# Two-layer attention on eight cores: scores and maxima on 64-row halves of the matrix array

## The chip, the cores and the metric

The kernel runs on all 8 cores of one Trainium2 chip, one image of the batch on each, with no exchange between them. The metric is the time of the slowest core in microseconds (us). In the text PE is TensorE, DVE is VectorE, ACT is ScalarE, POOL is GpSimd and SP is SyncE, whose queue issues most of the transfers.

## The reference, cut to what matters

Two layers run one after the other, each a group norm, an attention with 8 heads of 64 channels over 1024 positions, and an output projection with a residual. For one image (C = 512, T = 1024) a layer is

```
h = group_norm(x) * gamma + beta              # 32 groups
q, k, v = Wq h + bq, Wk h + bk, Wv h + bv     # 8 heads of 64 channels
attn = softmax(q^T k / 8)                     # 1024 x 1024 for each head
o = attn v                                    # per head
x = x + Wo o + bo
```

## The kernel before, in words

**Tiles.** A core holds x as 4 tiles of 128 channels x 1024 positions (`x_res`). T is cut into 2 halves of 512 and into 8 tiles of 128. Every factor of a projection is split into a high and a low part (`w_hi`, `w_lo`, `h_hi`, `h_lo`), so that a product is three matmuls (`three`, called in `project`, L983 is its matmul). PSUM has 8 banks of 128 x 512: three for scores, three for all other work, two (O0, O1) for the outputs of the heads.

**Attention of head h.** Scores are made transposed, keys on the partitions: for each key tile j (a step, 8 to a head) `scores` fills two banks, one for each half of the queries, with two matmuls each. The first (L1155) has 128 rows: the low and high part of k, stacked, against the high part of q, twice. The second (L1160) has 65 rows: the high part of k and a row of ones, against the low part of q and a row that holds minus each query's maximum. ACT takes the exponential of each bank into `probs` (L692). `values` (L1170) multiplies v with `probs` in plain fp32: for each key tile one matmul for each half of the queries, on the two 64-column halves of the array, into one bank. It is called for two key tiles at every second step (`VALUES_AT`).

**The maxima** of head h+1 are made while head h runs: for each tile of 128 queries and each half of the keys one 128-row matmul into a bank (kind "max" of `fill`, L1052; 16 in a head), reduced on DVE (L756). After 8 of them L764 folds them into a column, and four small matmuls (kind "mrow", L1058) turn that into a row, which ACT writes to `q_lm` (L651).

**The denominators.** DVE adds the first two tiles of `probs` (L884), POOL the other six (L565), "den" (L1070) sums over the partitions with a matmul of ones, ACT copies the result to `dens`, DVE inverts it in two pieces (L891), and SP spreads it over the partitions with eight transfers (L463). `normalize` (L905) multiplies the head's output bank with it, and `o_high` (L679) and `o_low` (L912) split each pair of heads for the output projection.

**q and k** of the next pair of heads are projected in the odd heads, each bank drained by ACT (L623, then copies L631 and L633) and DVE (L748).

**Order.** Each engine runs its own list in the order of the program, and semaphores tie the lists together. The lists of strings EVEN_STEPS, ODD_STEPS and LAST_STEPS say at which step of a head PE issues what; each other item takes the next of the three work banks in turn, and `claim` makes PE wait until what stood in a bank has been taken out. DVE walks through the same steps; ADD_AT, RECIP_AT and NORMALIZE_AT say at which step it adds, inverts and normalizes. Before, the head just past is normalized at step 4 or 5 of the next one. `values` of head h claims its output bank from the `normalize` of head h-2.

Of the kernel before, what the change touches and what calls it, by code (L numbers as in the profile page):

```python
# [15 lines left out]
F32 = mybir.dt.float32  # L16
F32R = mybir.dt.float32r
ALU = mybir.AluOpType
# [36 lines left out]
PROBS = 5  # L55


STACK = [0, 2, 0, 1, 0, 2, 0, 1]


S0, S1, S2, W0, W1, W2, O0, O1 = range(8)
SCORE_BANKS, WORK_BANKS, OUT_BANKS = [S0, S1, S2], [W0, W1, W2], [O0, O1]
# [4 lines left out]
SUMMED_BANK = {("k", 0, 0): W2, ("q", 0, 0): S0, ("v", 0, 0): W0, ("v", 1, 0): W1,  # L67
               ("k", 0, 1): S1, ("q", 0, 1): S2}


def max_pair(head, tile):
    return [("max", head, tile * HALVES + n) for n in range(HALVES)]
# [4 lines left out]
MIX = ["v0 v1 m0 v2 m1 v3 v4 m2 m3 v5 m4 m5 v6 m6 m7 r0 v7 r1",  # L77
       "v2 m0 v3 m1 m2 v4 m3 m4 v5 m5 m6 m7 v6 r0 v7 r1"]
MIX_BANKS = [(W0, W1), (W0, W1), (W2, S0), (W0, W1), (W2, S0), (S1, S2), (W0, W1), (W2, S0)]

ACT_START = ["hk0a hk1a hq0a ck0a ck1a cq0a v0 hq1a v1 cq1a v2 hk0b hk1b v3 hq0b hq1b v4 v5 ck0b r0 ck1b cq0b cq1b v6 v7 r1",
             "hk1a hk0a v0 hq0a ck1a v1 ck0a cq0a hq1a cq1a hq0b hk0b v2 hk1b v3 hq1b ck0b cq0b v4 cq1b ck1b v5 v6 r0 v7 r1"]
DVE_START = ["lk0a lk1a m0 lq1a lq0a m1 lk0b lq0b lk1b m2 m3 lq1b m4 m5 m6 m7",
             "lk1a lk0a lq1a lq0a m0 lk0b lq0b m1 lk1b m2 m3 lq1b m4 m5 m6 m7"]


def mixed(layer):

    items = []
    for word in MIX[layer].split():
        kind, n = word[0], int(word[1])
        if kind == "v":
            items.append((("v", n, 0), OUT_BANKS[1 - n % 2]))
        elif kind == "m":
            items.extend(zip(max_pair(0, n), MIX_BANKS[n]))
        else:

            first = HALVES * layer * HEADS * JT  # L100
            items.append((("mrow", 0, n), SCORE_BANKS[(first + 1 + n) % 3]))
    return items


def start_order(words):

    items = []
    for word in words.split():
        if word[0] in "hcl":
            kind = {"h": "hi", "c": "copy", "l": "lo"}[word[0]]  # L110
            items.append((kind, (word[1], 0, int(word[2])), "ab".index(word[3])))
        elif word[0] == "m":
            items.extend(max_pair(0, int(word[1])))
        else:
# [21 lines left out]
def head_slots():  # L136
    heads = []
    for h in range(HEADS):
        nxt, pair = h + 1, (h + 1) // 2
        queues = {"Q": [("q", pair, n) for n in range(HALVES)], "K": [("k", pair, n) for n in range(HALVES)],  # L140
                  "M": [i for t in range(JT) for i in max_pair(nxt, t)], "R": [("mrow", nxt, n) for n in range(HALVES)]}
        heads.append([])
        for step in LAST_STEPS if h == LAST else ODD_STEPS if h % 2 else EVEN_STEPS:
            slots = []
            for slot in step.split(","):
                items = []
                for kind in slot:
                    if kind == "D":
                        items += [("den", h - 1, 0)] if h else []
                    else:  # L150
                        items.append(queues[kind].pop(0))
                slots.append(items)
            heads[-1].append(slots)
        assert h == LAST or not (queues["M"] or queues["R"])
    return heads


SLOTS_OF = head_slots()
HEAD_ITEMS = [i for head in SLOTS_OF for step in head for slot in step for i in slot]

OUT_ITEMS = [(m, n) for m in range(KT) for n in range(HALVES)]
OUT_BANK = dict(zip(OUT_ITEMS, [W0, W1, W2, S0, S1, S2, W0, W1]))
# [9 lines left out]

POOL_START = [
    [("rstd", 0, 0), ("rstd", 1, 0), ("low", 0, 0), ("low", 0, 1), ("rstd", 2, 0), ("low", 1, 0), ("low", 1, 1), ("rstd", 3, 0), ("w", WV0, 0), ("w", WV0, 1), ("w", WV1, 0), ("w", WV1, 1)],
    [("w", CHUNKS + WV1, 0), ("rstd", 0, 0), ("w", CHUNKS + WV1, 1), ("low", 0, 0), ("rstd", 1, 0), ("low", 0, 1), ("low", 1, 0),
     ("rstd", 2, 0), ("low", 1, 1), ("low", 2, 0), ("rstd", 3, 0), ("low", 2, 1)]]
# [28 lines left out]

ADD_2_AT = (3, 0)
LAST_RECIP_AT = 4


def fills(layer, takes):

    items = SUMMED[layer] + [i for i, _ in mixed(layer)] + HEAD_ITEMS
    return [i for i in items if takes(i)]


def for_act(item):
    return item[0] in ("q", "k", "v", "mrow") or (item[0] == "den" and item[1] < SPREAD)
# [24 lines left out]
ORDER = {
    "filled_act": [fills(n, for_act) for n in range(LAYERS)],
    "filled_dve": [fills(n, for_dve) for n in range(LAYERS)],
    "hi": [of(act_start(n), "hi") + pair_work("hi", "qk") for n in range(LAYERS)],
    "copy": [of(act_start(n), "copy") + pair_work("copy", "qk") for n in range(LAYERS)],  # L250
    "act": [of(act_start(n), "v", "mrow") + [i for i in HEAD_ITEMS if for_act(i) and i[0] not in "qk"] for n in range(LAYERS)],
# [26 lines left out]
def build(nc, x, weights, params, y):  # L278
# [8 lines left out]
    with ctx:  # L287
# [1001 lines left out]
```

## Time and profile before

| | us |
|---|---|
| median of 3 runs | 538.42 (537.11 to 538.97) |
| the profiled execution | 538.69 |
| its span on core 2, the slowest | 537.0 |
| spans of the eight cores | 533.2 to 537.0 |
| granted TensorE clock, mean | 0.994 on core 2, 0.999 to 1.000 on the others |

The span runs from the first to the last instruction of the slowest core; the execution's time is 1.7 us more. Layer 0 is prepared until about 56 us, its heads run until 249.4 us, then come its output projection and the preparation of layer 1, whose heads run until 509.7 us, and the last output projection.

### The profile page before, as it was taken

What the parts mean: (1) busy time and instruction counts of PE and PEld (TensorE: products, weight loads), DVE (VectorE), ACT (ScalarE), POOL (GpSimd) and SP (SyncE); (2) the same over time, 40 slices, a digit from 0 to 9 for tenths busy, and PEclk for the clock granted to TensorE, in tenths of its full rate; (3) what the DMA queues carried; (4) which work ended last, traced back from release to release, by engine and by line L of the source; (5) the groups of instructions that cost most, each with busy time, mean ns of one, the idle gap of its engine ahead of it and who ended that gap; (6) DMA issues with size and microseconds to landing.
All of it is one profiled execution on the core that took longest, in us unless ns stands there. A gap on an engine that the chain in (4) does not pass through costs nothing.

```text
span 537.0 us, 6566 instructions; the slowest of 8 cores (533.2 to 537.0 us)
## 1 busy us (share of the span) xinstructions
PE 527.5 (98%) x2325; PEld 329.2 (61%) x2325; DVE 368.3 (69%) x566; ACT 300.4 (56%) x519; POOL 257.9 (48%) x144
## 2 busy tenths in 40 slices
PE   6999999999999999999999899999999999999997
PEld 4478666556655666545788675755565566555466
DVE  4677727776777578858772864487678767874873
ACT  2563759456845775472155746765586558546410
POOL 3620390956197629480061009375908790957000
PEclk9899999999999999999999999999999999999999
DMA  8120010100010100021010001020001000000004
GB/s 225 51 80 0 2 39 11 49 1 20 16 45 5 54 21 0 11 89 41 0 40 0 1 0 39 1 62 0 21 0 60 0 21 2 19 0 21 0 1 156
DMA packets 8960, 16.18 MB, mean 30 GB/s; under 512 B 2144, under 2 KB 5216, under 8 KB 8928
## 3 DMA queue, kind: packets, MB, share of 16 engines
q1 hardware_dynamic: 8784, 15.50, 9.3%
q8 instruction: 19, 0.31, 0.2%
q10 hardware_dynamic: 144, 0.26, 0.1%
q14 instruction: 13, 0.11, 0.1%
HBM read 10.51 MB, written 2.10 MB: 23 GB/s over the span
## 4 chain that ended last, share of the span: by engine, by line
PE 95%; DVE 1%; DMA 1%; ACT 1%; issue 0%; POOL 0%; SPq 0%; POOLq 0%
PE bank L983 30%; PE bank L1170 22%; PE bank L1155 13%; PE bank L1052 12%; PE bank L1160 11%; PE bank L1014 3%; PE bank L1058 2%; DMA x_res<-x 1%; PE bank L1070 1%; DVE q_lm L748 0%; PE bank L1078 0%; PE bank L1064 0%; DVE stats L772 0%; ACT q_hh L623 0%; ACT k_h L623 0%; ACT k_lh L633 0%
## 5 line engine op out<-in xcount | busy, mean ns | idle before, releaser
L756 DVE TENSOR_REDUCE mx<-bank 128x1 f32<-128x512 f32 x256 | 163.7, 683 | 59.3 <-PE bank L1052 55.6
L692 ACT ACTIVATE probs<-bank 128x512 f32<-128x512 f32 x256 | 143.4, 598 | 88.3 <-PE bank L1160 81.9
L565 POOL TENSOR_TENSOR sum_pool<-sum_pool,probs 128x1024 f32<-128x1024 f32 x68 | 162.7, 2393 | 7.3 <-ACT probs L692 2.5
L1170 PE MATMUL bank<-probs,v_sb 128*64 128x512 f32 x512 | 124.4, 605 | 0.0
L565 POOL TENSOR_TENSOR sum_pool<-sum_dve,probs 128x1024 f32<-128x1024 f32 x14 | 33.2, 2371 | 178.7 <-ACT probs L692 165.6
L1155 PE MATMUL bank<-q_hh,k_lh 128*128 128x512 f32 x256 | 107.2, 419 | 0.0
L1160 PE MATMUL bank<-q_lm,k_h 65*128 65x512 f32 x256 | 101.6, 397 | 0.0
L1052 PE MATMUL bank<-k_lh,q_hh 128*128 128x512 f32 x256 | 82.4, 406 | 1.9 <-ACT q_hh L631 1.5
L1155 PEld LDWEIGHTS bank<-q_hh,k_lh 128*128 128x128 f32 x256 | 48.3, 189 | 40.7 <-issue 18.7
L1170 PEld LDWEIGHTS bank<-probs,v_sb 128*64 128x64 f32 x512 | 30.9, 136 | 57.7 <-issue 30.2
L1052 PEld LDWEIGHTS bank<-k_lh,q_hh 128*128 128x128 f32 x256 | 46.7, 190 | 25.0 <-DVE mx L756 11.4
L983 PE MATMUL bank<-h_hi,w_hi 128*128 128x512 f32 x144 | 56.6, 393 | 0.0
L983 PE MATMUL bank<-h_hi,w_lo 128*128 128x512 f32 x144 | 56.3, 391 | 0.0
L983 PE MATMUL bank<-h_lo,w_hi 128*128 128x512 f32 x144 | 56.1, 390 | 0.0
L1160 PEld LDWEIGHTS bank<-q_lm,k_h 65*128 65x128 f32 x256 | 48.5, 189 | 8.9 <-issue 0.6
L525 POOL TENSOR_TENSOR w_lo<-w_stage,w_hi 128x512 fp32r<-128x512 f32 x28 | 38.0, 1378 | 31.3 <-ACT w_hi L589 31.3
L748 DVE SCALAR_TENSOR_TENSOR q_lm<-bank,par,q_hh 64x512 fp32r<-64x512 f32 x32 | 23.8, 748 | 31.2 <-ACT q_hh L623 30.7
L651 ACT ACTIVATE q_lm<-bank 1x512 fp32r<-1x512 f32 x32 | 18.7, 586 | 28.7 <-PE bank L1058 28.4
L884 DVE TENSOR_TENSOR sum_dve<-probs 128x1024 f32<-128x1024 f32 x16 | 19.9, 1245 | 19.2 <-ACT probs L692 19.2
L983 PEld LDWEIGHTS bank<-h_lo,w_hi 128*128 128x128 f32 x144 | 27.0, 188 | 5.9
L983 PEld LDWEIGHTS bank<-h_hi,w_hi 128*128 128x128 f32 x144 | 27.1, 188 | 5.9
L983 PEld LDWEIGHTS bank<-h_hi,w_lo 128*128 128x128 f32 x144 | 27.1, 188 | 5.7
(79 smaller groups left out, 594.9 us busy)
## 6 DMA issues: line engine op xcount, KB each, us to landing
w_stage<-weights SPq DMA_DIRECT2D x15, 512.0 KB, 3.5
recips<-dens SPq DMA_DIRECT2D x96, 32.0 KB, 1.8
y<-x_res SPq DMA_DIRECT2D x8, 256.0 KB, 2.2
x_res<-x SPq DMA_DIRECT2D x3, 512.0 KB, 10.4
sum_pool<-weights SPq DMA_DIRECT2D x1, 512.0 KB, 11.9
x_res<-x ACTq DMA_DIRECT2D x1, 256.0 KB, 5.0
x_res<-x SPq DMA_DIRECT2D x1, 256.0 KB, 4.8
par<-params SPq DMA_DIRECT2D x1, 28.0 KB, 7.0
```

The source lines that it names most:

```text
L525: gp.tensor_tensor(w_lo[:, slot, half_of(n)], landing(chunk)[:, half_of(n)], w_hi[:, slot, half_of(n)].bitcast(F32), ALU.subtract).then_in ...
L565: gp.tensor_tensor(sum_pool[:, :], (sum_dve if first else sum_pool)[:, :], probs_of(layer, h, tile)[:, :], ALU.add).then_inc(adds_pool, 1)
L651: sc.activation(q_lm[STACK[a]][D:D + 1, half_of(n)], ps[0:1, :], ACT.Copy, scale=-1.0).then_inc(act_drained, 1)
L692: sc.activation(probs_of(layer, h, j)[:, half_of(n)], bank[SCORE_BANKS[g % 3]][:, :], ACT.Exp, scale=SCALE).then_inc(exps_done, 1)
L748: v.scalar_tensor_tensor(out=out, in0=ps[rows, :], scalar=bias, in1=hi.bitcast(F32), op0=ALU.add, op1=ALU.subtract).then_inc(dve_drained, 1)
L756: v.reduce_max(mx[:, t, n:n + 1], ps[:, :], axis=AX.X).then_inc(dve_drained, 1)
L884: v.tensor_tensor(sum_dve[:, :], so_far[:, :], probs_of(layer, h, tile)[:, :], ALU.add).then_inc(adds_dve, 1)
L983: done = mm(out, a, b, start=(first and i == 0), stop=(last and i == 2))
L1052: mm(out[:, :], q_hh[s][:, t * P:(t + 1) * P], k_lh[s][:, half_of(half)], start=True, stop=True).then_inc(filled_dve, 1)
L1155: mm(out, k_lh[s][:, keys], q_hh[s][:, half], start=True, stop=False)
L1160: mm(out, k_h1[s][:, keys], q_lm[s][:, half], start=False, stop=True).then_inc(scores_made, 1)
L1170: done = mm(o_ps[h % 2][rows_of(half), :], v_sb[:, j, h * D:(h + 1) * D], probs_of(layer, h, j)[:, half_of(half)], start=(j == 0), stop=(j ...
```

## The change

`scores`: each query half has its own half of the array's rows. `qh` and `ql` hold the high and low parts of q for a pair of heads; for the second half of the queries the two heads' rows are exchanged, so that for each head one query half lies on rows 0 to 63 and the other on rows 64 to 127. Keys are needed on both row groups: `kxh`, `kxl` hold them as projected, `kyh`, `kyl` with the heads exchanged, made by transfers from `kxh`, `kxl` (SP, `swap`, 8 for each pair of heads). A step is four pairs of 64-row matmuls (high with high, low with high, high with low, and a row of ones with the row of maxima), the two of a pair into the two banks of one slot. A maximum item is one pair of 64-row matmuls of the high parts alone (8 in a head), with one reduction on DVE over two banks. The exponential too is one instruction over two banks.

PSUM now has three slots of two banks for everything but the head outputs. Scores, maxima, q, k, rows of maxima and denominators take them in turn. q and k of the next pair move to steps 1 and 3 of the even heads. `values` is called at steps 0, 2, 4 and 6, and there is one more buffer of probs. DVE adds after its items of step 2, inverts after those of step 3, and normalizes head h-2 after those of step 1 of head h. `o_high` and `o_low` of a pair stand at steps 2 and 3 of heads 3, 5 and 7.

```diff
-PROBS = 5
+PROBS = 6
+SLOT_COUNT = 3
-MIX = ["v0 v1 m0 v2 m1 v3 v4 m2 m3 v5 m4 m5 v6 m6 m7 r0 v7 r1",
-       "v2 m0 v3 m1 m2 v4 m3 m4 v5 m5 m6 m7 v6 r0 v7 r1"]
+MIX = ["v0 v1 m0 m1 v2 m2 m3 v3 m4 m5 v4 v5 m6 m7 v6 r v7",
+       "v2 m0 m1 v3 m2 m3 v4 m4 m5 v5 m6 m7 v6 r v7"]
-EVEN_STEPS = ["MM,,,", "MM,,MM,", "D,MM,,", ",,MM,", ",MM,,", ",MM,,MM", ",,,R", ",,R,"]
-ODD_STEPS = [",,,QQ", ",D,KK,", ",,MM,", ",,MM,", "MM,,,MM", ",,MM,R", ",MM,,MM", ",,MM,R"]
-LAST_STEPS = [",,,", ",,,", ",,,", ",,,", ",D,,", ",,,", ",,,", ",,,"]
+EVEN_STEPS = ["S m V m", "S K m", "S V D m", "S Q m", "S m V m", "S m", "S V R", "S"]
+ODD_STEPS = ["S m V m", "S m", "S V D m", "S m", "S m V m", "S m", "S V R", "S"]
+LAST_STEPS = ["S V", "S", "S V D", "S", "S V", "S", "S V", "S"]
+VALUES_AT = {0: (-1, range(6, JT)), 2: (0, range(2)), 4: (0, range(2, 4)), 6: (0, range(4, 6))}
...
-VALUES_AT = [[], [2, 1]] * (JT // 2)
-SPLIT_AT = {(0, 3): QK1, (1, 3): QK2, (3, 3): QK3, (4, 2): WO0, (5, 3): WO1,
-            (6, 5): CHUNKS + QK0, (7, 3): CHUNKS + WV0}
-O_HIGH_AT = {(2, JT - 1): 0, (4, JT - 1): 1, (LAST, 0): 2}
-O_LOW_AT = {(2, JT - 1): 0, (4, JT - 1): 1, (LAST, 3): 2}
-ADD_AT = ((1, 3), (1, 0))
-RECIP_AT = ({(4, 0): [0], (4, 1): [1]}, {(1, 1): [0, 1]})
-NORMALIZE_AT = (5, 4)
+SPLIT_AT = {(1, 3): QK2, (3, 3): QK3, (4, 2): WO0, (5, 3): WO1, (6, 5): CHUNKS + QK0, (7, 3): CHUNKS + WV0}
+O_HIGH_AT = {(3, 2): 0, (5, 2): 1, (7, 2): 2}
+O_LOW_AT = {(3, 3): 0, (5, 3): 1, (7, 3): 2}
+ADD_AT = 2
+RECIP_AT = 3
+NORMALIZE_AT = 1
+LAST_NORMALIZE_AT = 1
+LAST_RECIP_AT = 3
...
+            def swap(layer, pair):
+                s = pair % 2
+                for n in range(HALVES):
+                    sp.wait_ge(hi_made, upto("hi", layer, ("hi", "k", pair, n, 0)))
+                    for half in range(HALVES):
+                        sp.dma_start(kyh[s][rows_of(half), half_of(n)].bitcast(F32), kxh[s][rows_of(1 - half), half_of(n)].bitcast(F32)).then_inc(k_hi_swapped, 16)
...
-                v.reduce_max(mx[:, t, n:n + 1], ps[:, :], axis=AX.X).then_inc(dve_drained, 1)
+                v.reduce_max(mx[:, t:JT:JT // HALVES, n], slot_ps[SLOT_OF[layer][item]][:, :, :], axis=AX.X).then_inc(dve_drained, 1)
...
-                        elif h > 0 and j == NORMALIZE_AT[h % 2]:
-                            normalize(layer, h - 1)
+                        else:
+                            if j == ADD_AT:
+                                for tile in TILES["dve"][h]:
+                                    if tile == 1:
+                                        add(layer, h, tile)
+                            if h == LAST - 1 and j == ADD_AT + 1:
+                                add(layer, h, 2)
+                            if h > 0 and j == RECIP_AT:
+                                for piece in range(PIECES):
+                                    reciprocal(layer, h - 1, piece)
+                            if h > 1 and j == NORMALIZE_AT:
+                                normalize(layer, h - 2)
...
+            def maxima(layer, item):
...
+                for n in range(HALVES):
+                    rows = rows_of(group_of(h, n))
+                    q = qh[s][rows, n * NH + t * P:n * NH + (t + 1) * P]
+                    mm(slot_ps[slot][:, n, :], q, keys_of(h, group_of(h, n))[0][rows, half_of(half)], start=True, stop=True).then_inc(filled_dve, 1)
...
-            def scores(layer, h, j, n):
+            def scores(layer, item):
+                _, h, j = item
+                slot, s = SLOT_OF[layer][item], h // 2 % 2
+                for place in (2 * slot, 2 * slot + 1):
+                    claim(place, exps_done, steps(layer, h, j))
...
+                for part in range(4):
+                    if part == 3 and j == 0:
+                        pe.wait_ge(row_parts, 5)
+                        pe.wait_ge(act_drained, upto("act", layer, ("mrow", h)))
+                    for n in range(HALVES):
+                        rows = rows_of(group_of(h, n))
+                        k_high, k_low = keys_of(h, group_of(h, n))
+                        a, b = [(k_high[rows, keys], qh[s][rows, half_of(n)]), (k_low[rows, keys], qh[s][rows, half_of(n)]),
+                                (k_high[rows, keys], ql[s][rows, half_of(n)]), (one_row[rows, :], mrow[h % 2][rows, :])][part]
+                        done = mm(slot_ps[slot][:, n, :], a, b, start=(part == 0), stop=(part == 3))
+                        if part == 3:
+                            done.then_inc(scores_made, 1)
```

## Rows read from the trace of the kernel before

**Rows 1.** The page, busy time of PE and DVE: us, share of the span, instructions.
```profile
PE 527.5 (98%) x2325; PEld 329.2 (61%) x2325; DVE 368.3 (69%) x566; ACT 300.4 (56%) x519; POOL 257.9 (48%) x144
```
**Rows 2.** The page, the chain that ended last, by engine and by line.
```profile
PE 95%; DVE 1%; DMA 1%; ACT 1%; issue 0%; POOL 0%; SPq 0%; POOLq 0%
PE bank L983 30%; PE bank L1170 22%; PE bank L1155 13%; PE bank L1052 12%; PE bank L1160 11%; PE bank L1014 3%; PE bank L1058 2%; DMA x_res<-x 1%; PE bank L1070 1%; DVE q_lm L748 0%; PE bank L1078 0%; PE bank L1064 0%; DVE stats L772 0%; ACT q_hh L623 0%; ACT k_h L623 0%; ACT k_lh L633 0%
```
**Rows 3.** Stretches (length; PE, PEld, DVE, ACT, POOL busy; clock; DMA): head 0; heads 1, 2.
```profile
56.00:75.30 19.30, 19.30 (x88) 10.79 (x85) 11.68 (x19) 12.38 (x22) 12.05 (x7) 1.00 0.08 28
75.30:127.60 52.30, 52.30 (x242) 31.46 (x241) 35.00 (x54) 32.01 (x57) 33.31 (x15) 1.00 0.07 21
```
**Rows 4.** The chain in order of time: start us, us; fp32 matmuls, projection matmuls.
```profile
20.08 1.82 PE bank L1014 x4
...
76.43 5.46 PE bank L983 x24
```
**Rows 5.** Timeline of PE and its weight loads around values: start us, us, engine, line.
```profile
197.91 0.64 PE L1052 MATMUL bank<-k_lh,q_hh 128*128 128x512 f32 x2
...
198.48 1.94 PE L1170 MATMUL bank<-probs,v_sb 128*64 128x512 f32 x8
...
200.34 0.30 PEld L1052 LDWEIGHTS bank<-k_lh,q_hh 128*128 128x128 f32 x2 [0.81 <-DVE mx L756]
200.34 0.73 PE L1052 MATMUL bank<-k_lh,q_hh 128*128 128x512 f32 x2
...
200.91 0.40 PE L1155 MATMUL bank<-q_hh,k_lh 128*128 128x512 f32 x1
```
**Rows 6.** Timeline: from PE to DVE, and from DVE back to PE.
```profile
196.51 0.63 PE L1052 MATMUL bank<-k_lh,q_hh 128*128 128x512 f32 x2
...
196.94 2.70 DVE L756 TENSOR_REDUCE mx<-bank 128x1 f32<-128x512 f32 x4 [0.25 <-PE bank L1052]
...
300.08 0.75 DVE L748 SCALAR_TENSOR_TENSOR k_lh<-bank,par,k_h 64x512 fp32r<-64x512 f32 x1
...
300.89 0.51 PE L1052 MATMUL bank<-k_lh,q_hh 128*128 128x512 f32 x1 [0.18 <-DVE k_lh L748]
```
**Rows 7.** Groups of DVE by shape: count, busy us, mean ns, idle before, releaser.
```profile
L756 DVE TENSOR_REDUCE mx<-bank 128x1 f32<-128x512 f32 x256 | 163.7, 683 | 59.3 <-PE bank L1052 55.6
L748 DVE SCALAR_TENSOR_TENSOR q_lm<-bank,par,q_hh 64x512 fp32r<-64x512 f32 x32 | 23.8, 748 | 31.2 <-ACT q_hh L623 30.7
...
L905 DVE TENSOR_TENSOR o_nat<-bank,recips 64x512 f32<-64x512 f32 x32 | 22.0, 688 | 12.2 <-DMA recips<-dens 11.5
L891 DVE RECIPROCAL dens<-dens 128x128 f32<-128x128 f32 x24 | 21.8, 928 | 0.0
L884 DVE TENSOR_TENSOR sum_dve<-probs 128x1024 f32<-128x1024 f32 x16 | 19.9, 1245 | 19.2 <-ACT probs L692 19.2
...
L912 DVE SCALAR_TENSOR_TENSOR o_lo<-o_nat,par,o_hi 128x512 fp32r<-128x512 f32 x8 | 12.1, 1531 | 2.1 <-ACT o_hi L679 1.9
...
L764 DVE TENSOR_REDUCE mcol<-mx 128x4 fp32r<-128x8 f32 x32 | 5.2, 161 | 1.1
```
**Rows 8.** Timeline of DVE, operations one behind another.
```profile
219.81 1.22 DVE L884 TENSOR_TENSOR sum_dve<-sum_dve,probs 128x1024 f32<-128x1024 f32 x1
...
220.96 1.28 DVE L756 TENSOR_REDUCE mx<-bank 128x1 f32<-128x512 f32 x2
...
222.16 0.94 DVE L891 RECIPROCAL dens<-dens 128x128 f32<-128x128 f32 x1
```
**Rows 9.** Groups of ACT by shape.
```profile
L692 ACT ACTIVATE probs<-bank 128x512 f32<-128x512 f32 x256 | 143.4, 598 | 88.3 <-PE bank L1160 81.9 <-POOL sum_pool L565 5.2 <-issue 0.3
L623 ACT ACTIVATE q_hh<-bank,par 64x512 fp32r<-64x512 f32 x32 | 21.8, 683 | 10.4 <-PE bank L983 9.8
```
**Rows 10.** The first maximum of layer 1, after 1.46 us without a matmul.
```profile
296.81 0.70 PE L1052 MATMUL bank<-k_lh,q_hh 128*128 128x512 f32 x2 [1.46 <-ACT q_hh L631]
```
**Rows 11.** DMA issues by line: KB each, median us from issue to landing.
```profile
recips<-dens SPq DMA_DIRECT2D x96, 32.0 KB, 1.8
```

More of the change, by code:

```diff
@@ L85 @@
[L85 to L102, printed above, removed]
@@ L137, in head_slots, with head_steps @@
+    return items
+def head_steps():
     heads = []
     for h in range(HEADS):
-        nxt, pair = h + 1, (h + 1) // 2
-        queues = {"Q": [("q", pair, n) for n in range(HALVES)], "K": [("k", pair, n) for n in range(HALVES)],
-                  "M": [i for t in range(JT) for i in max_pair(nxt, t)], "R": [("mrow", nxt, n) for n in range(HALVES)]}
+        pair, maxima = h // 2 + 1, 0
         heads.append([])
[L143 to L153, printed above, removed]
@@ L154, in head_slots @@
-        assert h == LAST or not (queues["M"] or queues["R"])
-    return heads
-SLOTS_OF = head_slots()
-HEAD_ITEMS = [i for head in SLOTS_OF for step in head for slot in step for i in slot]
+        for j, step in enumerate(LAST_STEPS if h == LAST else ODD_STEPS if h % 2 else EVEN_STEPS):
+            items = []
+            for token in step.split():
+                if token == "S":
+                    items.append(("scores", h, j))
+                elif token == "m":
+                    items.append(("max", h + 1, maxima))
+                    maxima += 1
+                elif token == "V":
+                    back, tiles = VALUES_AT[j]
+                    if h + back >= 0:
+                        items.append(("values", h + back, tuple(tiles)))
+                elif token in "KQ":
+                    if pair < PAIRS:
+                        items.append((token, pair))
+                elif token == "R":
+                    items.append(("mrow", h + 1))
+                elif h > 0:
+                    items.append(("den", h - 1))
+            heads[-1].append(items)
@@ L163, with slots_of @@
+        assert maxima == (0 if h == LAST else JT)
+    return heads
+STEPS = head_steps()
+HEAD_ITEMS = [i for head in STEPS for step in head for i in step]
+def slots_of(layer):
+    uses = [i for i in start_items(MIX[layer]) + HEAD_ITEMS if i[0] not in ("v", "values")]
+    return {i: (FIRST_USE[layer] + n) % SLOT_COUNT for n, i in enumerate(uses)}, (FIRST_USE[layer] + len(uses)) % SLOT_COUNT
+SLOT_OF, NEXT_SLOT = zip(*[slots_of(layer) for layer in range(LAYERS)])
 OUT_ITEMS = [(m, n) for m in range(KT) for n in range(HALVES)]
-OUT_BANK = dict(zip(OUT_ITEMS, [W0, W1, W2, S0, S1, S2, W0, W1]))
+OUT_BANK = [{item: (2 * first + n) % (2 * SLOT_COUNT) for n, item in enumerate(OUT_ITEMS)} for first in NEXT_SLOT]
@@ L867, in start @@
                     h_low(layer, kt, n)
-                places = SUMMED_BANK | dict(mixed(layer))
-                for item in dve_start(layer):
+                for item in start_items(DVE_START[layer]):
                     if item[0] == "lo":
-                        low(layer, item[1], item[2], bank[places[item[1]]])
+                        low(layer, item[1:], bank[SUMMED_BANK[item[1:4]]])
                     else:
-                        maximum(layer, item, bank[places[item]])
+                        maximum(layer, item)
             def add(layer, h, tile):
@@ new lines, in max_rows @@
+            def max_rows(layer, item):
+                slot, h = SLOT_OF[layer][item], item[1]
+                claim_for(layer, item, 2 * slot, 2 * slot + 1)
+                pe.wait_ge(maxima_made, layer * HEADS + h + 1)
+                for n in range(HALVES):
+                    for t in range(JT // HALVES):
+                        done = mm(slot_ps[slot][0:1, n, t * P:(t + 1) * P], mcol[:, n * 4 + t:n * 4 + t + 1], ident_r[:, :], start=True, stop=True)
+                done.then_inc(filled_act, 1)
@@ L1162, in values @@
             def values(layer, h, j):
-                pe.wait_ge(exps_done, HALVES * steps(layer, h, j))
+                pe.wait_ge(exps_done, steps(layer, h, j))
                 if j == 0:
```

514 lines of the change are left out of this document (250 added, 264 removed).

## The prediction

> **What bounds the kernel now.** I read the page first. PE is busy for 98% of the span, DVE for 69% [rows 1]. Busy can hide waits, so the chain that ended last comes next: 95% of it is PE, 12% the maxima (L1052), 24% the scores (L1155, L1160) [rows 2]. The stretches show that this holds everywhere: heads 1 and 2 take 52.30 us and PE is busy in all of it, at a granted clock of 1.00; two more pairs of heads in layer 0 look the same [rows 3]. A head without its share of projections takes about 20.65 us: 52.30 less 48 projection matmuls at 5.46 us for 24 [rows 4], halved. So today a matmul taken out is time gained, and every wait put before PE is time lost.
>
> **What PE gains.** A 512-column matmul follows the one before by 0.233 us (0.63 us for two, whose last lasts 0.40 us) [rows 6]. Maxima go from 128 matmuls a layer to 64 pairs, scores stay at four slots a step. What a pair of 64-row matmuls costs no row shows. The nearest is values: 8 fp32 passes on 64-column halves start 1.86 us apart from what follows, where the whole array takes 1.82 us for 4 [rows 4, 5]; so halves do run side by side at full speed. Two weight loads go with each pair, and two loads start 0.11 us apart (0.30 us for two, one is 0.19) [rows 5]: 0.22 us, just below 0.233. I take 0.233 for a pair; the bounds are 0.213 (faster by 13 us over the 640 pairs) and 0.378 (two loads of 0.19 that can't overlap). The gain is 64 x 0.233 = 14.9 us a layer.
>
> On the Trainium skill's page "TensorE: Matmul & The Clock Gate" (Part 3, Measured speedup vs the span model) four row tiles gave 3.07 times, not 4, so a group took 1.30 times as long as one matmul. By that, as an estimate, a pair would cost 0.30 us and the sum would end near 605 us. No row here shows row tiles, and the row on column halves speaks against it.
>
> **Switches of the array's form.** Values start 0.57 us after the last two full matmuls began, where 0.47 would be due, and the two behind them take 0.57 instead of 0.47 [rows 5]. So a way in or out of a form costs some 0.10 us, and values cost 0.10 + 1.86 + 0.13 = 2.09 us, as before. New are the switches between 64-row and full matmuls: six projections of q or k and about five groups of v in a layer at 0.23, seven rows of maxima at 0.13: 3.5 us a layer. Bounds: nothing, or twice that. Net gain on PE 11.4 us a layer, 23 in all. With every wait hidden a head would take 19.2 us.
>
> **What one thing behind another costs.** DVE or ACT starts 0.43 us after a matmul's start, so 0.20 us after PE is free for the next; PE resumes 0.06 us after DVE's end [rows 6]. A reduction over 1024 is 0.683 plus 512 more elements at (683-161)/504 ns: 1.21 us, and the next may start after 1.13 (two of 512 start 0.60 apart) [rows 7, 8]; bounds 0.68 and 1.37. The addition holds DVE for 1.14, a reciprocal for 0.87, normalize for 1.41 with both halves, a low part for 0.75 and 0.70 to the next [rows 7, 8]. One exponential over two banks, at the same ratio, is 1.05 for 0.598, a high part 0.68 [rows 9].
>
> **The waits that the new order makes.** Each item takes the slot of the third item before it. The maximum that ends step 0 thus holds up the scores of step 2: 0.20 + 1.21 + 0.06 = 1.47 us, and between them stand only five pairs, 1.16 us.
> (a) 0.31 us at step 2, and (c) the same at step 4, in heads 1, 3, 5 and 6, which have no projections: 2.5 us a layer.
> (b) Values at step 2 claim the output bank that head h-2 left, and that head is now normalized in step 1, behind that step's maximum. In heads 3, 5, 6: the maximum starts on DVE 0.20 us after its matmuls, normalize at 1.33, PE may go on at 2.80; its scores and the switch fill it until 1.34: 1.46 us. In heads 2 and 4 the low part of k comes first (high part from 0.20 to 0.88, low from 0.93, maximum at 1.64, normalize at 2.77, PE at 4.24 against 1.39): 2.85 us. In head 7 the exponential, the addition and normalize stand in line (3.87 against 1.03): 2.84 us. Together 12.9 us a layer. Before, the same work stood at steps 4 and 5 of the head ahead, where nobody waited.
> (d) From the start of step 2's maximum on DVE: addition, maximum, two reciprocals, two maxima, then the release: 1.13 + 1.14 + 1.13 + 2 x 0.87 + 1.13 + 1.27 = 7.54 us until step 6's scores have their slot. PE, with 16 pairs, the wait (c) and values, is there at 5.93. That is 1.61 us in heads 1, 3, 5 and 6. In heads 3 and 5 the two `o_low` (1.53 each) stand in that line and add 3.06, in head 6 the second addition adds 1.14. Together 13.7 us a layer.
> (e) In heads 0, 2, 4 the q projection's second half is drained in two pieces, ACT 0.20 to 0.88, DVE 0.93 and 1.63 to 2.38, PE at 2.44 against 1.29 for step 4's maximum: 1.15 us. Behind it, with maximum and reciprocals, step 6's scores wait for 7.60 against 6.15: 1.45 us in heads 2 and 4. Together 6.4 us a layer.
> (f) Head 0 has no values at step 0, so its second scores wait 0.8 us for the exponential; (g) head 7's values wait for exponentials, 0.5 us.
> The sum is 36.8 us a layer, 73.6 in all.
>
> **What moves for nothing.** ACT loses its copies and half of its dispatches, but its idle time costs nothing now. POOL's six additions of 2.4 us and its splits fit a head of over 21 us, with the sixth buffer. The transfers of exchanged keys stand on SP between weight loads; like the spreads (1.8 us to land [rows 11]) they are issued in step 1 of a head whose pair is needed 20 us later. If that cover went, each pair would cost at least those 1.8 us. At the start of layer 1 they aren't covered fully: key high part, issue and landing against the 2.7 us of v2 leave about 0.4, where today 1.46 us and two shorter gaps stand, 2.4 together [rows 10]: a gain of 2.0 once. Head 0 has 1.5 us of waits today, 19.3 against 17.8 for its work [rows 3]; they go, 3.0 in all.
>
> **Sum.** 538.7 (the profiled execution; the median is 0.3 below) - 22.8 - 2.0 - 3.0 + 73.6 = 584.5; against the median 584.2. I take 583.
>
> **Rivals.**
> A, PE stays the bound: DVE catches up during values and projections and the waits vanish. For it: DVE would be busy for only two thirds of the time, and the old order with equally many claims shows almost no wait. Against it: normalize now stands right before the values that claim its bank, and (b) can't be hidden by anything in the list. Time 538.4 - 28 = 511 us. It decides below 28 us of waits, 1.7 us a head, 0.38 of my sum; between lie 520 to 545. Chance 0.07, and 0.04 for between, of it half faster or the same.
> B, the halves don't run side by side: 640 x 0.233 = 149 us more, of which 55 are taken from the waits, since DVE gets more time: about 678 us. For it: no row with row tiles. Against it: the column halves. Chance 0.06. This is the case in which the change does not do what it says.
> C, a pair is bound by its two weight loads, 0.378 us: 93 us more, 38 of them out of the waits, so 639; between 0.233 and that lies 605 for 0.30. For it: 0.22 of loads against 0.233 leaves nothing to spare. Against: loads start 0.11 apart. Chance 0.08.
> The forecast has what is left, 0.75.
>
> **How the numbers follow.** Within the forecast the reduction at 1.37 instead of 1.21 adds some 12 us, switches add or take 7, the pair at 0.213 takes at most 13 but some of that returns as waits, and `o_low` without POOL beside it (0.75) takes 6. With the waits a third smaller the sum is 560. The range 545 to 625 leaves out A, part of between, most of C, and B: 2 in 10. What a measurement can tell from no change here is about 0.3%. Faster: A and a little of between, 0.09; same 0.02; slower 0.89.
>
> **What would show it.** In the profile after: the pairs of scores start 0.23 us apart and the two of a pair together. The reduction has x128 and about 1.21 us. PE's busy share falls to about 85 to 88%, or its share of the chain does, with DVE's normalize and maxima on the chain. In heads 2 to 7 the first values of a head start right after L905's end. A pair of heads (2 and 3) takes 61 us instead of 52.3. I am wrong if pairs start 0.3 us apart or more (C, B), or if values of step 2 start without a wait for `o_nat` (A).

## The result and the profile after

The changed kernel takes 634.73 us (633.92 to 635.07) where the kernel before takes 537.76 beside it: 1.180 times as long [1.176, 1.185]. The forecast of 583 had the sign and half of the size. In experiment 6 one of two runs was disturbed, and its time is the other one's. The page of the changed kernel, core 1:

```profile
PE 550.4 (87%) x2837; PEld 317.5 (50%) x2837; DVE 335.2 (53%) x398; ACT 237.0 (37%) x303; POOL 257.4 (41%) x146
...
PE 65%; DVE 23%; issue 4%; ACT 3%; DMA 3%; POOL 1%; SPq 0%; ACTq 0%; DVEq 0%; POOLq 0%
```

Against [rows 1, 2], DVE does less (335.2 us for 368.3) and yet holds 23% of the chain where it held 1%. PE's idle time, span less busy, rose from 9.5 to 83.0 us (633.4 - 550.4). Its busy time rose as well, by 22.9 us, though 128 matmul slots were taken out. The two have different causes. The idle time first, by groups (the last columns: idle time before the group, and what ended it):

```profile
L1197 PE MATMUL out<-probs,v_sb 128*64 128x512 f32 x512 | 143.4, 686 | 25.5 <-DVE o_nat L922 22.9 <-ACT probs L727 2.5
L1065 PE MATMUL slot<-kyh,qh 64*128 64x512 f32 x128 | 58.8, 472 | 0.0
L1065 PE MATMUL slot<-kxh,qh 64*128 64x512 f32 x128 | 57.9, 465 | 30.5 <-DVE mx L775 16.2 <-DVE ql L768 6.4 <-DMA kyh<-kxh 4.6
...
L1185 PE MATMUL slot<-qh,kxh 64*128 64x512 f32 x128 | 57.5, 449 | 19.9 <-DVE mx L775 11.8 <-DVE recips L959 6.5 <-ACT probs L727 1.6
```

Values (L1197) wait for `normalize` (L922); scores (L1185) and maxima (L1065) for slots that DVE has not emptied. These waits are in the prediction's list. Not in it are the waits for the last head's reciprocal (L959) and for the key transfers.

The busy time is the clock's. Two lines of the view of cores:

```profile
core 1: 633.4 us, clock 0.935
core 2: 623.2 us, clock 0.953
```

Before, the mean was 0.994 to 1.000. On core 1, 6.5% of 633.4 us is up to 41 us lost to it; before it was 3. The stretches show where (length; PE, PEld, DVE, ACT, POOL busy; clock; DMA): heads 0, 1, 3 and 5 of layer 0, and one values period.

```profile
61.00:91.80 30.80, 28.67 (x163) 18.02 (x164) 14.50 (x15) 12.13 (x15) 10.96 (x5) 1.00 0.15 35
91.80:113.10 21.30, 19.73 (x132) 9.84 (x130) 12.27 (x12) 10.70 (x14) 12.86 (x7) 1.00 0.10 33
150.70:178.60 27.90, 21.73 (x132) 10.61 (x130) 17.18 (x16) 11.78 (x16) 17.08 (x9) 0.94 0.10 29
193.20:196.60 3.40, 3.40 (x12) 0.81 (x12) 0.00 (x0) 0.00 (x0) 0.00 (x0) 0.51 0.90 228
216.30:246.50 30.20, 24.34 (x130) 11.27 (x128) 17.18 (x16) 11.73 (x16) 17.68 (x9) 0.83 0.09 27
```

Heads 0 and 1 run at full clock; head 1 takes 21.30 us, where the forecast comes to 21.4 (19.2 of work and 2.2 of waits). From head 2 on the clock falls again and again to 0.5 (1.2 GHz): the trace has 17 stretches of 3.4 or 6.8 us at that level, two before the heads and 15 in heads 2 to 7 of the two layers. What PE did before such a fall, as the chain has it (start us, us):

```profile
190.25 1.22 DVE mx L775
191.46 0.59 DVE o_nat L922
...
192.08 0.70 DVE o_nat L922
192.79 0.14 issue
192.92 3.40 PE out L1197 x8
...
212.86 1.87 PE out L1197 x8
```

PE waits for the maximum and `normalize`, idle for 2.74 us, and the eight matmuls behind the wait take 3.40 us; the same eight, behind no wait of this kind, take 1.87. The Trainium skill's page "TensorE: Matmul & The Clock Gate" (Part 1, What's actually happening) says that the gate's default is the low rate and that activity releases it; this trace agrees, 0.51 behind the wait against 1.00 in the busy heads.

The pairs themselves are as the change meant them (timeline of PE, start us, us):

```profile
204.36 0.39 PE L1185 MATMUL slot<-qh,kyh 64*128 64x512 f32 x1
204.36 0.39 PE L1185 MATMUL slot<-qh,kxh 64*128 64x512 f32 x1
204.59 0.39 PE L1185 MATMUL slot<-qh,kyl 64*128 64x512 f32 x1
204.60 0.39 PE L1185 MATMUL slot<-qh,kxl 64*128 64x512 f32 x1
204.82 0.39 PE L1185 MATMUL slot<-ql,kyh 64*128 64x512 f32 x1
```

Two matmuls start together and the next pair 0.23 us later.

Where the 96.4 us between the spans stand: the first scores of layer 0 come 4.5 us later (61.0 for 56.5), heads 0 to 6 take 36.6 us more in layer 0 and 35.2 in layer 1, head 7 until its last step 12.3 more in each, the way from one layer to the other is 3.5 shorter and the end 0.9.

### The profile page after: what moved, and what is told of

Its sections match the earlier page's. It is cut to its first block, busy times and chain, and to the rows that moved or that the text cites. A ratio compares the mean times of both kernels' runs of the same rounds, so it can differ in the third digit from the quotient of the medians.

```text
span 633.4 us, 7415 instructions; the slowest of 8 cores (623.2 to 633.4 us)
## 1 busy us (share of the span) xinstructions
PE 550.4 (87%) x2837; PEld 317.5 (50%) x2837; DVE 335.2 (53%) x398; ACT 237.0 (37%) x303; POOL 257.4 (41%) x146
## 4 chain that ended last, share of the span: by engine, by line
PE 65%; DVE 23%; issue 4%; ACT 3%; DMA 3%; POOL 1%; SPq 0%; ACTq 0%; DVEq 0%; POOLq 0%
PE slot L998 20%; PE out L1197 18%; PE slot L1185 13%; DVE mx L775 10%; PE out L998 5%; PE slot L1065 4%; DVE dens L908 3%; DVE sum_dve L901 2%; DVE o_nat L922 2%; PE slot L1030 2%; PE slot L1074 1%; DMA kyh<-kxh 1%; DVE ql L768 1%; ACT probs L727 1%; PE slot L1087 1%
## 5 line engine op out<-in xcount | busy, mean ns | idle before, releaser
L775 DVE TENSOR_REDUCE mx<-slot 128x2 f32<-128x1024 f32 x128 | 151.8, 1214 | 156.4 <-PE slot L1065 156.2
L727 ACT ACTIVATE probs<-slot 128x1024 f32<-128x1024 f32 x128 | 128.8, 1024 | 171.5 <-PE slot L1185 170.3
L1197 PE MATMUL out<-probs,v_sb 128*64 128x512 f32 x512 | 143.4, 686 | 25.5 <-DVE o_nat L922 22.9
L1065 PE MATMUL slot<-kxh,qh 64*128 64x512 f32 x128 | 57.9, 465 | 30.5 <-DVE mx L775 16.2
L1197 PEld LDWEIGHTS out<-probs,v_sb 128*64 128x64 f32 x512 | 35.5, 150 | 93.4 <-issue 79.2
L1185 PE MATMUL slot<-qh,kxh 64*128 64x512 f32 x128 | 57.5, 449 | 19.9 <-DVE mx L775 11.8
L1065 PEld LDWEIGHTS slot<-kxh,qh 64*128 64x128 f32 x128 | 23.4, 188 | 76.6 <-DVE mx L775 27.6
L1065 PE MATMUL slot<-kyh,qh 64*128 64x512 f32 x128 | 58.8, 472 | 0.0
L1185 PE MATMUL slot<-qh,kyh 64*128 64x512 f32 x128 | 58.4, 457 | 0.0
L1185 PE MATMUL slot<-mrow,one_row 64*128 64x512 f32 x256 | 54.2, 408 | 0.0
L1185 PE MATMUL slot<-qh,kyl 64*128 64x512 f32 x128 | 52.2, 408 | 0.0
L1185 PE MATMUL slot<-ql,kyh 64*128 64x512 f32 x128 | 52.2, 408 | 0.0
L1185 PE MATMUL slot<-qh,kxl 64*128 64x512 f32 x128 | 52.1, 407 | 0.0
L1185 PE MATMUL slot<-ql,kxh 64*128 64x512 f32 x128 | 52.1, 407 | 0.0
L1185 PEld LDWEIGHTS slot<-qh,kxh 64*128 64x128 f32 x128 | 24.8, 194 | 43.1 <-DVE mx L775 23.1
## 6 DMA issues: line engine op xcount, KB each, us to landing
sum_pool<-weights SPq DMA_DIRECT2D x1, 512.0 KB, 11.4
```

The source lines that it names most:

```text
L727: sc.activation(probs_of(layer, h, j)[:, :].rearrange("p (n c) -> p n c", n=HALVES), slot_ps[SLOT_OF[layer]["scores", h, j]][:, :, :], ACT ...
L775: v.reduce_max(mx[:, t:JT:JT // HALVES, n], slot_ps[SLOT_OF[layer][item]][:, :, :], axis=AX.X).then_inc(dve_drained, 1)
L1065: mm(slot_ps[slot][:, n, :], q, keys_of(h, group_of(h, n))[0][rows, half_of(half)], start=True, stop=True).then_inc(filled_dve, 1)
L1185: done = mm(slot_ps[slot][:, n, :], a, b, start=(part == 0), stop=(part == 3))
L1197: done = mm(o_ps[h % 2][rows_of(half), :], v_sb[:, j, h * D:(h + 1) * D], probs_of(layer, h, j)[:, half_of(half)], start=(j == 0), stop=(j ...
```

## The experiments

All times stand beside the kernel before on the same chip; a ratio is to it. Experiments 1 to 6 change the kernel after. The diffs are cut to their main lines.

**1. Normalize moved away from values.** Head h-1 is normalized at step 6 of head h, with its spreads ahead of the weight loads on SP.

```diff
-NORMALIZE_AT = 1
+NORMALIZE_AT = 6
-                            if h > 1 and j == NORMALIZE_AT:
-                                normalize(layer, h - 2)
+                            if h > 0 and j == NORMALIZE_AT:
+                                normalize(layer, h - 1)
```

> Only the place of normalize changes: head h-1 at step 6 of head h instead of head h-2 at step 1 (the spreads are issued ahead of the weight loads on SP, so that they land in time). Theory W (waits, and a clock that falls behind them): the first values of heads 2 to 7 no longer wait for o_nat; about 26 us of waits go and with them the low clock in the values behind them, some 14 us of the 41 us that the clock took: 590 to 600 us, mean clock 0.96 to 0.97. Rival F (the 64-row form itself brings the low clock): the waits go, the clock stays near 0.94, 608 us.

596.25 us, ratio 1.105 [1.101, 1.109], with mean clocks of 0.956 to 0.967 on the eight cores. The place of this one item (with its spreads) costs 38 us: between the two traces PE's idle time falls by 24.3 us (83.0 to 58.7) and its busy time, with the same matmuls, by 13.8 (550.4 to 536.6). Step 2 of heads 2 to 7, which took 5.2 to 8.7 us, takes 3.7 to 3.9.

**2. The reciprocals and the low part of o moved too**, on top of 1.

```diff
-O_LOW_AT = {(3, 3): 0, (5, 3): 1, (7, 3): 2}
+O_LOW_AT = {(3, 6): 0, (5, 6): 1, (7, 3): 2}
-RECIP_AT = 3
+RECIP_AT = 4
```

> As x1, and the reciprocals one step later (behind both maxima of step 4) and o_low of pairs 0 and 1 at step 6. Theory W: the scores of step 6 no longer wait 1.6 to 4.7 us; another 30 us of waits and most of the rest of the low clock go: 545 to 560 us, mean clock above 0.98; odd heads of 19.5 to 20.5 us. Rival F: clock stays near 0.94 and the time near 580.

598.67 us, ratio 1.110 [1.106, 1.113]: 39 above the end of what was expected. Step 5 did fall (2.49 to 1.60 us in an even head), but step 1 of the next head grew by 2.1 to 3.2 us in heads 3, 5 and 6 and by 1.6 to 3.5 in heads 2 and 4. The reciprocals, a step later, are not yet spread when DVE comes to `normalize` at step 6 (in 9 waits it stands idle for 44.5 us until they have landed), and the next head's maxima stand behind it. SP's queue entered the chain with 6%. A wait was traded for a wait.

**3. The last head.** Its reciprocal (3.36 us from a slot) one step earlier.

```diff
-                            if j == LAST_RECIP_AT:
+                            if j == LAST_RECIP_AT - 1:
                                 v.reciprocal(recips[:, :], slot_ps[SLOT_OF[layer][den]][:, 0, :]).then_inc(dve_drained, 1)
+                            if j == LAST_RECIP_AT:
```

> As after, with head 7's reciprocal of the denominators one step earlier on DVE (step 2, before the third addition). Theory W: the scores that wait 3.25 us for recips wait about 1 us, and run at full clock: head 7 shorter by 3 to 5 us, 625 to 629 us in all. If head 7 is long for another reason: 634 us.

621.39 us, ratio 1.152 [1.148, 1.155]: 13 us less than after, more than expected. The two waits for it, 6.5 us together, are gone; PE's idle time as a whole fell by 5.0 us (83.0 to 78.0) and its busy time, with the same matmuls, by 8.4 (550.4 to 542.0), which is clock. The slot of the denominators is held until the reciprocal has run, and scores two items on wait for it.

**4. Useless work in the wait.** 96 matmuls (5 or 11 a head, 48 a layer), while PE waits for `normalize`, into the slot that the denominators take next and that is nearly free: PE waits 1.2 us for it in all. Nothing of the output changes. The loop, without its calls:

```diff
+                for _ in range(times):
+                    mm(slot_ps[slot][:, 0, :], kxh[s][:, 0:P], qh[s][:, 0:NH], start=True, stop=True)
```

> As after, with useless full matmuls (5 in heads 3, 5, 6, 11 in heads 2, 4, 7) into the slot of the denominators just before the first values of a head, where PE waits for normalize; they fill the wait and nothing else. Theory W: the wait is as long, but the clock stays up, so these values take 1.9 us instead of about 3.4: 620 to 626 us and a mean clock of 0.955 to 0.965, although PE has 98 matmuls more. Rival F: the clock stays at 0.94 and the time at 634 or more.

623.34 us, ratio 1.155 [1.152, 1.159], clocks 0.957 to 0.965 (the text above says 98 matmuls; the trace has 96 more than after). From the page and the view of lines:

```profile
PE 562.1 (90%) x2933; PEld 330.6 (53%) x2933; DVE 335.4 (54%) x398; ACT 237.1 (38%) x303; POOL 257.5 (41%) x146
L1195 PE MATMUL slot<-qh,kxh 128*128 128x512 f32 x96 | 25.2, 404 | 1.2 <-DVE kxl L768 1.2
```

A kernel with 25 us more of matmuls is 11 us faster. None of them does anything for the output; what they change is what PE does while it waits, and so the clock behind the wait. Without the useless ones PE is busy for 536.9 us, 13.5 less than the same matmuls take in the kernel after. This shows that the clock costs time of its own, beside the waits.

**5. The two halves one after the other.** The four matmuls of one row half in program order, then the four of the other.

```diff
-                for part in range(4):
-                    for n in range(HALVES):
+                for n in range(HALVES):
+                    for part in range(4):
```

> As after, but the eight matmuls of a scores step in the other order: the four of the first query half on one row group, then the four of the other. What a pair is worth. If two matmuls run side by side only when they are neighbours on different halves, a step's scores take seven or eight slots of 0.23 us instead of four: 90 to 119 us more work on PE, of which the waits take about 45 and the clock gives back up to 30: 665 to 690 us. If PE overlaps halves however they are ordered: 634 us.

637.98 us in one run, 3 more than the kernel after; 3.3 us of its idle time is a wait for the row of maxima that stood in front of all eight matmuls. The timeline of PE (start us, us):

```profile
100.52 0.39 PE L1185 MATMUL slot<-qh,kxh 64*128 64x512 f32 x1
100.53 0.50 PE L1185 MATMUL slot<-qh,kyh 64*128 64x512 f32 x1
100.76 0.39 PE L1185 MATMUL slot<-qh,kxl 64*128 64x512 f32 x1
100.87 0.39 PE L1185 MATMUL slot<-qh,kyl 64*128 64x512 f32 x1
100.98 0.39 PE L1185 MATMUL slot<-ql,kxh 64*128 64x512 f32 x1
```

Both halves run at once still, each at its own 0.23 us. So the pairing in the program is not what makes them overlap; rival B was ruled out by the profile after already.

**6. What the first three taught, together.** Head h-2 is normalized at step 0 of head h, where its spreads have long landed; reciprocals at step 4; the low part of o at step 7; the last head as in 3; spreads ahead of weight loads.

```diff
-O_LOW_AT = {(3, 3): 0, (5, 3): 1, (7, 3): 2}
+O_LOW_AT = {(3, 7): 0, (5, 7): 1, (7, 3): 2}
-RECIP_AT = 3
-NORMALIZE_AT = 1
-LAST_NORMALIZE_AT = 1
+RECIP_AT = 4
+NORMALIZE_AT = 0
+LAST_NORMALIZE_AT = 0
```

> As after, with four places of DVE changed together: reciprocals after both maxima of step 4, normalize of head h-2 at step 0 of head h (the transfers of the reciprocals have landed there, unlike in x2), o_low of pairs 0 and 1 at step 7, head 7's reciprocal one step earlier; spreads ahead of weight loads on SP. Theory W: a plain head takes 20 to 20.5 us, a head with q and k 33.2 less 0.9 for step 5, first values of a head and step 6 no longer wait; left are 0.3 us at steps 2 and 4, 1.15 behind q, the start. 550 to 560 us, clock above 0.985. Rival F: clock below 0.96 and 575 or more.

558.6 us, clock 0.986 to 0.994. PE waits 1.4 us for `normalize` in all, where it waited 22.9. With PE's work and its order untouched, 76 of the 97 us are gone: they were the order on DVE and on SP's spreads, and what followed from it. The matmuls on 64 rows are the same as in the kernel after, and the clock is back, so the form does not lower the clock by itself.

**7. The first key transfers ahead of the weight loads**, on top of 6.

```diff
+                swap(layer, 0)
                 if layer == 0:
...
                 ahead(QK2)
-                swap(layer, 0)
```

> As y2, with the key transfers of pair 0 issued ahead of the loads of QK1 and QK2 on SP. Theory W: the first maximum of layer 0 no longer waits 4.6 us for kyh (the landing of 6.95 us was behind two loads of 512 KB), nor does the clock fall there: 5 to 8 us less than y2. If the landing is slow by itself: the same as y2.

551.57 us, ratio 1.025 [1.019, 1.032]. In the kernel after, the chain held one transfer of keys for 6.95 us (31.32 to 38.27), behind two weight loads of 512 KB; now the transfers cost 0.3 us of idle time and the first scores come at 57.4 us, where 6 had 64.1.

**8. PE's order**: both maxima of step 0, and those of steps 2, 4 and 6, ahead of the values and projections, on top of 7.

```diff
-EVEN_STEPS = ["S m V m", "S K m", "S V D m", "S Q m", "S m V m", "S m", "S V R", "S"]
-ODD_STEPS = ["S m V m", "S m", "S V D m", "S m", "S m V m", "S m", "S V R", "S"]
+EVEN_STEPS = ["S m m K V", "S m", "S m Q V D", "S m", "S m V", "S m", "S m V R", "S"]
+ODD_STEPS = ["S m m V", "S m", "S m V D", "S m", "S m V", "S m", "S m V R", "S"]
```

> As y3, with the items of PE in another order: both maxima of step 0 before the values, and in the other steps with values the maximum before them; k at step 0 and q at step 2 of the even heads, before the values, so that values stand between every drain and the item that needs its slot. Theory W: a plain head takes 19.4 to 19.9 us, a head with q and k 30.6 to 31.2, nothing in a head waits more than 0.2 us: 520 to 530 us, faster than before. If the 64-row form cost time by itself, it would stay above 538.

547.05 us, ratio 1.017 [1.011, 1.023]: 17 above the end of what was expected. The waits for DVE went, and others took their place: maxima waited 15.1 us in 49 waits for the exponential (L727). A maximum takes the slot of the scores two blocks earlier; they end, the exponential takes 1.02 us, and only some 1.16 us of pairs cover that and the two hand-overs. Heads 3 and 5 had a step 4 of 5.0 us for 3.8.

**9 to 12. The high part of o, and k and q one step later.** All four have, on top of 8:

```diff
-EVEN_STEPS = ["S m m K V", "S m", "S m Q V D", "S m", "S m V", "S m", "S m V R", "S"]
+EVEN_STEPS = ["S m m V", "S m K", "S m V D", "S m Q", "S m V", "S m", "S m V R", "S"]
```

and differ in where ACT and DVE split o:

```
 in 8:  O_HIGH_AT = {(3, 2): 0, (5, 2): 1, ...}   O_LOW_AT = {(3, 7): 0, (5, 7): 1, ...}
 in 9:  O_HIGH_AT = {(3, 6): 0, (5, 6): 1, ...}   O_LOW_AT = {(3, 7): 0, (5, 7): 1, ...}
 in 10: O_HIGH_AT = {(3, 4): 0, (5, 4): 1, ...}   O_LOW_AT = {(3, 7): 0, (5, 7): 1, ...}
 in 11: O_HIGH_AT = {(3, 0): 0, (5, 0): 1, ...}   O_LOW_AT = {(3, 2): 0, (5, 2): 1, ...}
 in 12: as in 10, and the odd list again that of 7:
-ODD_STEPS = ["S m m V", "S m", "S m V D", "S m", "S m V", "S m", "S m V R", "S"]
+ODD_STEPS = ["S m V m", "S m", "S V D m", "S m", "S m V m", "S m", "S V R", "S"]
```

> y4_order with the high parts of o of heads 3 and 5 drained after step 6 in place of step 2, and the k and q projections one step later, in the odd steps that have no values. Theory (the 0.8 us that a k or q item waits for the exponential, and the 1.2 us by which step 4 of heads 3 and 5 is longer, are waits of these two places alone): 6 projections lose some 0.8 us each and four heads 1.2 us each, so 537 to 543 us, heads 3 and 5 at 20.6 us and the even heads at some 31.3. Rival (every period of values keeps its wait for an exponential wherever the items stand, and the low part of q then delays the addition): 546 to 549. Either way the waits of maxima for the exponential (PE slot L1065 behind ACT probs L727) keep some 0.3 us each.

9 took 558.54 us, ratio 1.036 [1.033, 1.039], 15 above the end of what was expected. Heads 3 and 5 came to 20.63 us as expected and the even head 2 to 31.26, but heads 4 and 6 grew to 36.7 and 25.7, with a lower clock again (0.95 and 0.93 in them). The timeline of DVE across the start of head 4:

```profile
155.29 0.17 DVE L782 TENSOR_REDUCE mcol<-mx 128x8 fp32r<-128x16 f32 x1
158.43 5.62 DVE L929 SCALAR_TENSOR_TENSOR o_lo<-o_nat,par,o_hi 128x512 fp32r<-128x512 f32 x2 [2.98 <-ACT o_hi L714]
163.97 2.34 DVE L775 TENSOR_REDUCE mx<-slot 128x2 f32<-128x1024 f32 x2
```

DVE stood idle for 2.98 us for the high part, then two low parts took 5.62 us, and the maxima of the new head stood behind them.

> z1 with the high parts of o after step 4 of heads 3 and 5 (beside values, with no row of denominators to drain) and the low parts still at step 7. In z1 heads 3 and 5 came down to 20.63 us as expected, but heads 4 and 6 grew to 36.7 and 25.7: the two low parts took 2.83 us each, with POOL's additions beside them, and started late. Theory (it is the 5.6 us beside POOL that delay the maxima of the next head): the low parts start some 3 us earlier, heads 3 and 5 stay at 20.6, heads 4 and 6 are some 2 us longer than 31.3 and 20.5, clock about 1.00: 543 to 549 us. Rival (only the late start hurt): 537 to 541 us.

> z1 with the high parts of o after step 0 of heads 3 and 5 and the low parts at step 2, before POOL has begun to add. Theory: the low parts take 0.75 us each in place of 2.83, heads 3 and 5 take 20.6 to 21.3 us, heads 4 and 6 some 31.3 and 20.5, clock about 1.00: 537 to 542 us, level with the kernel before. Rival (the low parts are slow wherever they stand, or ACT's wait for the normalized head delays the exponential of step 1 by over 1 us): heads 3 and 5 at 23 us or more, 547 or more.

10 took 535.70 us against 537.47, ratio 0.9965 [0.995, 0.998], the first version ahead of the kernel before, by a third of a per cent; 11 took 538.22, ratio 1.0026 [1.0008, 1.0045]. The low parts of 9, 10 and 11 (min/median/max in ns):

```profile
L929 DVE SCALAR_TENSOR_TENSOR o_lo<-o_nat,par,o_hi x4: 2831/2846/2859, 158.4 to 431.2; 128x512 fp32r<-128x512 f32 x4
```

```profile
L929 DVE SCALAR_TENSOR_TENSOR o_lo<-o_nat,par,o_hi x4: 1011/1950/2883, 157.3 to 417.0; 128x512 fp32r<-128x512 f32 x4
```

```profile
L929 DVE SCALAR_TENSOR_TENSOR o_lo<-o_nat,par,o_hi x4: 744/747/750, 145.4 to 406.0; 128x512 fp32r<-128x512 f32 x4
```

The same instruction takes 0.75 us while POOL is idle and 2.85 beside POOL's additions. But in 10 two of them take 3.82 us and head 4's step 0 is 3.78 us, as long as head 2's: started 2.0 us ahead of head 4's first scores, where those of 9 started 1.0 us behind them, they delay nobody. So the rival held for 10 (it was the late start that cost; the time lies 1.3 us below even its range), and the theory for 11's instruction, though that placing gains nothing: heads 3 and 5 are 0.58 us longer there. The page "SBUF — State Buffer" of the Trainium skill (Who interferes with whom) has DVE with two inputs in SBUF and a POOL operation that reads SBUF share a pair of ports under an exclusive lock; the three rows agree, and the low part of q or k, with one input in PSUM, took 0.73 to 0.75 us in all three traces, four times in each beside POOL's additions.

> z2 with the odd heads' list as in y3 (the maximum of a step with values behind the values, not ahead of them). In y3 head 1 took 20.34 us, in z2 20.62: with the maximum ahead of values it waits 0.34 us for an exponential at each of the four periods of values, behind them there are three waits of some 0.35 at the steps without values. Theory (the waits belong to the place of the item in the odd heads' own list): heads 1, 3, 5, 6 lose 0.3 us each, 2.3 us in all, 532 to 535 us. Rival (the high part of o after step 4 then delays a maximum behind the values, as in y3 where heads 3 and 5 took 21.76): heads 3 and 5 at 21 us or more and 536 to 541 us.

12 took 538.25 us against 539.37, ratio 0.998 [0.9965, 0.9996]. Head 1 fell to 20.31 us as expected, but heads 3 and 5 stayed at 20.64 (the rival had 21 or more) and head 6 grew to 20.98, and the 532 to 535 us of the theory were missed. Its interval overlaps that of 10; nothing is gained.

The page of 10, core 4:

```profile
PE 513.8 (96%) x2837; PEld 305.2 (57%) x2837; DVE 342.2 (64%) x398; ACT 236.1 (44%) x303; POOL 257.8 (48%) x146
...
PE 78%; ACT 12%; DVE 4%; issue 3%; DMA 2%; POOL 0%; ACTq 0%; SPq 0%; POOLq 0%; DVEq 0%
...
L1065 PE MATMUL slot<-kxh,qh 64*128 64x512 f32 x128 | 52.4, 421 | 9.8 <-ACT probs L727 8.4
```

and its chain in head 1:

```profile
87.11 1.03 ACT probs L727
88.14 0.14 issue
88.28 0.50 PE slot L1065 x2
88.78 1.87 PE out L1197 x8
90.65 1.17 PE slot L1185 x5
```

PE has 13.7 us less to do than before (527.5 to 513.8) and 12.4 us more idle time (9.5 to 21.9). What is new in the idle time is a loss of some 0.34 us at 42 of the 64 periods of values, behind the exponential. The timeline of PE there:

```profile
88.28 0.47 PE L1065 MATMUL slot<-kxh,qh 64*128 64x512 f32 x1 [0.16 <-ACT probs L727]
88.28 0.50 PE L1065 MATMUL slot<-kyh,qh 64*128 64x512 f32 x1
88.71 1.94 PE L1197 MATMUL out<-probs,v_sb 128*64 128x512 f32 x8
```

The pair ahead of it had started at 87.70, so 0.58 us stand where 0.233 would.

## Why the prediction was half right

**A pair costs 0.233 us: right.** Pairs start 0.23 us apart, so rivals B and C and the estimate from the Trainium skill's 3.07 times fall; the measurement decides.

**Where the 50.6 us between the sum and the trace stand.** On the profiled span the sum gives 582.8 us (537.0 - 22.8 - 5.0 + 73.6), the trace 633.4. Of the difference 36.6 us are matmuls at the low clock, 9.1 are a gain on PE that is not there, and 4.9 are idle time. The next three items say how.

**The clock: the step that failed.** I reckoned every matmul at full clock while putting 74 us of waits before them. The mean fell to 0.935. Experiment 10 issues the same 2837 matmuls at 0.994 and PE is busy in them for 513.8 us, where after it was 550.4: 36.6 us. That this is clock and comes with the waits, experiments 1 and 4 show, one by taking the waits for `normalize` out and one by filling them: PE's busy time for the same matmuls fell by 13.8 and by 13.5 us. With most of the other long waits gone as well (experiment 6) it fell by 32.1, to 518.3. The clock of 1.00 in the old heads [rows 3] was read from a PE that waited for nothing, and I carried it over to one that waits.

**PE's gain: too large.** The recorded net gain was 22.8 us; at a full clock it is 13.7 (experiment 10). A part of it is "values cost ... as before". Where a wait stands ahead of the last pair, the values start 0.43 us behind that pair (88.28 and 88.71 above), 0.20 over its own 0.233. Where no wait stands there, the trace of experiment 10 has

```profile
68.01 0.38 PE L1065 MATMUL slot<-kyh,qh 64*128 64x512 f32 x1
...
68.33 1.94 PE L1197 MATMUL out<-probs,v_sb 128*64 128x512 f32 x8
```

0.32 us, 0.09 over, as the 0.10 of [rows 5]. The first holds in 42 periods and costs some 0.11 us in each, 4.6 us. The rest, some 4.5 us, I did not place.

**The waits: right in place, about right in size, and in part by luck.** The sum has 68.6 us more idle time (73.6 of waits less 5.0 of old ones that go), and it rose by 73.5. But 11.1 of that (6.5 and 4.6, below) was not in my list, so what was in it came to some 62. Waits for `normalize` are 22.9 for 25.8 forecast. Experiments 1 and 6 show that they were DVE's order. Head 1 took 21.30 us for 21.4. The two low parts of head 3 took 3.51 us for 3.06. The 3.0 us that were to go in head 0 were not there: [rows 3] have PE busy for all of its 19.30 us. Two numbers have no row behind them or are a little off, and nothing hangs on them: [rows 5] give 0.10 us for a switch back, not 0.13, and a head without its projections comes to 20.69 us, not 20.65.

**The last head: mis-sized.** I gave it 3.3 us of waits a layer, (b) and (g); it took 12.3 us more than before until its last step. The reciprocal that reads a slot for 3.36 us, once a layer, was not in my list and added 6.5 of idle time and low clock behind it. Moving it was worth 13 us for both layers (experiment 3).

**The start of layer 0: a cover that was not there.** I costed the key transfers at nothing but for layer 1, by the 1.8 us of the spreads. One of the first pair's landed after 6.95 us, behind weight loads on the same queue: 4.6 us of waits, and 7 us between experiments 6 and 7. That it stood behind the loads is what experiment 7 shows; it changed nothing else.

**Signs that would have shown it.** The reduction took 1.21 us, DVE stood on the chain and values came after `normalize` in heads 2 to 7, as said. PE's share of 87% came as said too, but by luck: busy time and span had both grown by the clock. Heads 2 and 3 took 65.5 us, not 61; that was the sign of what was missing.

## What to carry to other kernels

When PE is the bound at a full clock, price a new wait twice: its length, and the clock behind it. Short ones need not cost clock: experiment 10 has 41 waits for the exponential, 0.2 us each on average, and a mean clock of 0.994, where the wait of 2.74 us above was followed by 0.51. A half-array form that saves a few per cent of PE's work is worth only what the order of the other engines lets through; here the same PE work ran from 536 to 635 us by nothing but the places of `normalize`, the reciprocals, the two parts of o, the transfers and a few items in PE's list. Look first at which item a slot or bank is claimed from, and put nothing between its last reader and that claim.

## What the runs showed of the hardware

- Matmuls on the two row halves overlap though one half's four stand wholly ahead of the other's in the program: records of both interleave, each half's own 0.23 us apart (experiment 5). The Trainium skill's page "TensorE: Matmul & The Clock Gate" (Part 3, What overlaps and what doesn't) says that matmuls start in program order. This trace differs, and the measurement decides: the first of either half start 0.01 us apart, though one of them is fifth in the list, and ahead of the second (100.53 and 100.76).
- Matmuls with no use to the result made a kernel 11.4 us faster, through the clock (experiment 4).
- The last pair of 64-row matmuls ahead of values is followed by them after 0.32 us where no wait stands ahead of the pair, after 0.43 where one does (experiment 10).
- A DVE operation with both inputs in SBUF went from 0.75 to 2.85 us beside POOL's additions (experiments 9 and 11).
- A transfer of 128 KB that lands in 2.3 us at the median took 6.95 behind two of 512 KB (the kernel after, and experiment 7 without the wait).
